# Two transformer layers with routed experts: first-chunk products ahead of the router product, and three experts' weights loaded from the sync queue

## What was changed

Two edits.

1. On TensorE and on the scalar engine `first_chunk` moves inside the body: on TensorE from the end of the body to the place ahead of the router product L983, on the scalar engine from the end of the body to the place behind the normalisation L716 and ahead of the copies L724 and L729. Both layers have it. GpSimd's part stays.
2. The scalar engine's `first_chunk` no longer loads experts 4, 5 and 6. The sync engine loads them right behind the shared weights, ahead of its wait for the slot list.

```diff
             def experts(l):
                 a, m = A[l.n], B[l.n]
                 load_shared(sp, l)
+                if l.n == 0:
+                    for e in range(4, E - 1):
+                        load_expert(sp, l, 4 * e, m.weights_in)
...
                                              ).then_inc(a.xn_ready.sem, 1)
+                    if 0 <= i - DRAIN < l.FC:
+                        first_chunk(l, i - DRAIN)
                     b = i
...
                         ins.then_inc(a.q_ready.sem, 1)
-                    if 0 <= i - DRAIN < l.FC:
-                        first_chunk(l, i - DRAIN)
                 loop(body)
...
                 nc.scalar.copy(m.midT_s[0:r, c], ps[0:r, 1, 0:GN]).then_inc(m.up_copied.sem, 1)
-                if l.n == 0 and c in (1, 3, 5):
-                    load_expert(act, l, 4 * (4 + c // 2), m.weights_in)
...
                         ins.then_inc(a.cross_done.sem, 1)
+                    if 0 <= i - DRAIN < l.FC:
+                        first_chunk(l, i - DRAIN)
                     b = i - 5
...
                         ins.then_inc(a.pT_done.sem, 1)
-                    if 0 <= i - DRAIN < l.FC:
-                        first_chunk(l, i - DRAIN)
                 loop(body)
```

## What the kernel has to compute

```python
x = x + tanh(g_xattn[0]) * L0_xattn(layernorm(x), ctx, mask, ...)
x = x + tanh(g_ffn[0])   * L0_ffn(layernorm(x), router, w1, w3, w2, ws1, ws3, ws2)
x = x + tanh(g_xattn[1]) * L1_xattn(layernorm(x), ctx, ...)
x = x + tanh(g_ffn[1])   * L1_ffn(layernorm(x), Wr, rb, W1, W2, W3, Ws1, Ws2, Ws3)
# L0_ffn: scores = x @ router; each token goes to one of 8 experts (layer one: two of 8)
#   routed = (silu(x @ w1[e]) * (x @ w3[e])) @ w2[e], gated
#   shared = (silu(x @ ws1) * (x @ ws3)) @ ws2, for every token
```

## Where the time went without the edit

| what | us |
|---|---|
| runs, median of 3 (lowest to highest) | 916.05 (915.63 to 919.41) |
| profiled execution, its own time | 910.04 |
| its span, first to last instruction | 908.3 |
| TensorE busy in the span | 849.1 (93%) |
| vector engine, scalar engine, GpSimd busy | 375.2, 293.0, 176.1 |

### One profiled run, no edit

One profiled execution on the slowest core, in us unless ns is written; L12 is line 12 of the kernel. 1 busy time (PEld: TensorE's weight loads), 2 busy tenths in 40 slices (PEclk: granted clock), 3 DMA queues, 4 the chain that ended last, 5 costly groups with the idle time before them and its releaser, 6 DMA issues.

```text
span 908.3 us, 12851 instructions
## 1 busy us (share of the span) xinstructions
PE 849.1 (93%) x3908; PEld 595.2 (66%) x3908; DVE 375.2 (41%) x1361; ACT 293.0 (32%) x693; POOL 176.1 (19%) x202
## 2 busy tenths in 40 slices
PE   7999997999998999999959999989989999999994
PEld 6787784556555667667647888755746666666652
DVE  3799986251112222222246766658111111111127
ACT  2777763221101221221214555532012222222220
POOL 4111101122000222222121010012103333333221
PEclk9999999999999999999979999999799999999998
DMA  7466563503001110112056474400001111111126
GB/s 199 103 191 193 157 221 123 189 0 119 1 0 41 35 35 24 35 36 75 18 138 194 151 228 142 155 21 1 24 6 47 42 46 47 41 47 47 42 64 202
DMA packets 49163, 79.13 MB, mean 87 GB/s; under 512 B 5734, under 2 KB 31852, under 8 KB 49100
## 3 DMA queue, kind: packets, MB, share of 16 engines
q1 hardware_dynamic: 21552, 31.42, 12.0%
q10 hardware_dynamic: 21644, 31.40, 10.4%
q0 software_dynamic: 5904, 15.50, 5.8%
HBM read 65.43 MB, written 12.87 MB: 86 GB/s over the span
## 4 chain that ended last, share of the span: by engine, by line
PE 76%; DVE 3%; issue 2%; DMA 2%; ACT 2%; ACTq 1%; POOL 0%; SPq 0%; DVEq 0%; POOLq 0%
PE ps L1147 25%; PE ps L1162 13%; PE ps L1096 9%; PE ps L1074 6%; PE ps L1033 4%; PE ps L1170 4%; PE ps L918 2%; PE ps L970 2%; PE ps L995 2%; PE ps L1001 1%; PE ps L1049 1%; DMA work<-returned 1%; PE ps L1131 1%; PE ps L961 1%; PE ps L948 1%
## 5 line engine op out<-in xcount | busy, mean ns | idle before, releaser
L1147 PE MATMUL ps<-expert_weights,work 128*128 x616 | 232.6, 527 | 1.1 <-issue 0.9
L1147 PEld LDWEIGHTS ps<-expert_weights,work 128*128 128x128 f32 x616 | 114.2, 193 | 85.1 <-issue 54.5
L1162 PE MATMUL ps<-expert_weights,work 128*128 x532 | 128.2, 383 | 1.6 <-ACT work L821 1.6
L1162 PEld LDWEIGHTS ps<-expert_weights,work 128*128 128x128 f32 x532 | 99.1, 190 | 39.3 <-issue 25.3
L1779 POOL DMA_INDIRECT returned<-work,ints x56 | 55.2, 986 | 280.5 <-PE ps L1131 228.1
L821 ACT COPY work<-ps 128x512 f32<-128x512 f32 x56 | 32.8, 585 | 211.7 <-PE ps L1170 211.7
L1639 DVE TENSOR_TENSOR work<-work,ps 128x512 f32<-128x512 f32 x35 | 24.1, 687 | 134.8 <-PE ps L1147 134.8
L1636 DVE SCALAR_TENSOR_TENSOR work<-ps,work 128x352 f32<-128x352 f32 x42 | 24.5, 584 | 87.6 <-ACT work L814 66.9
L1726 POOL TENSOR_TENSOR x_stream<-x_stream,layer_constants 112x256 f32<-112x256 f32 x32 | 25.0, 780 | 182.1 <-DVE expert_weights L1320 170.9
L1770 POOL DMA_INDIRECT work<-xn_rows,ints x41 | 39.9, 972 | 104.6 <-PE ps L1131 73.8
L1624 DVE COPY work<-ps 128x256 f32<-128x256 f32 x56 | 23.8, 424 | 82.2 <-PE ps L1162 82.2
(11 more groups left out here) (297 smaller groups left out, 1287.2 us busy)
## 6 DMA issues: line engine op xcount, KB each, us to landing
expert_weights<-in_L_ffn_W_dram ACTq DMA_DIRECT2D x24, 512.0 KB, 4.8
work<-in_ctx_dram SPq DMA_DIRECT2D x32, 336.0 KB
expert_weights<-in_L_ffn_w_eDF_dram ACTq DMA_DIRECT2D x14, 704.0 KB, 5.0
expert_weights<-in_L_ffn_w_eFD_dram ACTq DMA_DIRECT2D x7, 640.0 KB, 6.9
xn_rows<-expert_weights ACTq DMA_DIRECT2D x32, 112.0 KB, 1.9
work<-returned SPq DMA_DIRECT2D x16, 224.0 KB, 3.2
expert_weights<-mask_rows SPq DMA_DIRECT2D x16, 164.1 KB, 3.6
work<-returned SPq DMA_DIRECT2D x16, 112.0 KB, 3.1
```

The lines of the kernel that those rows point to most:

```text
L1147: ins = mm(ps[:, 2 * half + h, 0:l.FH], m.gT[:, u % 2, k], w.rearrange("p a f -> p (a f)"), start=(k == 0), stop=(k == KD - 1))
L1162: ins = mm(ps[:, 7, 0:D], m.midT[0:r, c], w, start=(c == 0), stop=(c == l.FC - 1))
```

## On the chip

Run time went down by 1.6%.

The changed kernel took 902.12 us (median of four runs, 899.89 to 905.56) beside 916.08 us for the kernel before (915.63 to 919.41): a ratio of 0.9843 with a 95% interval from 0.9804 to 0.9882, that is 10.8 to 18 us faster. Two later comparisons gave 0.9852 (0.9821 to 0.9882) and 0.9883 (0.9834 to 0.9931). The forecast was 904.6 us, between 901.5 and 909. The sign and the place are right, and so is the size by these medians; by the traces the gain is smaller. Two of the forecast's terms are wrong, and the traces show which.

What follows compares the result with a forecast made beforehand. TensorE, busy 93% of the span, was taken as the bound, losing time where it stalls or runs slowly. Layer zero's 10.7 us plus layer one's 0.8 made 11.5 us off the 916.05 us median: 904.6 us, range 901.5 to 909.

Steps and rivals of the forecast that it cites:

- the removed stalls: Layer zero's last bodies: four router-product stalls (7.69 us), 0.21, overlap 0.64 and half clock 3.40 go, 11.94 us in sum.
- The bank wait: Layer zero: chunks 3, 4 and 5 wait some 0.3 us each for the scalar engine's copy, 0.9 us added.
- The logits wait: End of layer zero's last bodies: the first shared product waits for the logits copy, 0.55 us lost.
- the rank product: Layer zero: its 0.19 us wait goes, since the routing does not start a chunk later.
- Layer zero: Its last bodies gain 10.7 us: 11.94 + 0.19 - 0.9 - 0.55.
- The loads: Twelve DMA issues move to the sync engine at zero cost; far end 1 to 4 us if stores land late.
- Layer one: Four chunks in bodies 15 to 18 gain 0.8 us; stalls in bodies 19 and 20 and the slow L1074 stay.
- (a): Rival: half clock stays in the last bodies although stalls are short, costing 3.40 us: 908.0 us; chance 0.08.
- (b): Rival: stores wait for most of the sync queue's backlog, TensorE loses some 3.7 us: 908.3 us; chance 0.07.
- (e): Rival: as (b), with the backlog moving at 177 GB/s until 172, slower than before: 930 us; chance 0.03.
- (c): Rival: the routing hangs on the last logits, 3.1 us more at the rank product: 907.7 us; chance 0.04.
- (d): Rival: the bank wait costs what the stall did, so nothing is won: 914 to 918 us; chance 0.04.

Runs made afterwards that it cites:

- e1: The kernel before, unchanged, profiled a second time on the same chip; its profiled span was 912.0 us.
- e9: The kernel before, unchanged, profiled a third time; its profiled span was 913.7 us.
- e5: Changed kernel with GpSimd's product in layer zero's first shared group cut to one column of 448; profiled span 905.4 us.
- e6: Changed kernel with the scalar engine's silu ahead of the normalisation and TensorE's chunk waiting for the copy only before its second half; profiled span 901.7 us.
- e2: Kernel before with only the three expert loads moved to the sync queue, chunks left in place; median 905.31 us, ratio 0.9876.
- e3: Kernel before with only the chunks moved ahead of the router product, expert loads left on the scalar engine; median 911.1 us, ratio 0.9928.
- e4: The changed kernel, unchanged, run and profiled again; median 904.46 us.
- e12: Changed kernel with e6's edits in layer zero and layer one's chunks back behind the router product; median 903.04 us, ratio 0.9859.

## Afterwards

### Why the prediction was right, point by point

- **What bounds the kernel, and the removed stalls: right.** All 7.69 us ahead of the router product in layer zero are gone, the 0.21 too, and with them both chunks at the lower clock. That each of the two long stalls costs a chunk at half clock holds in two traces of three (3.40 us, and 2.92 in e1): in e9 one of them has no slow chunk behind it, and the term is 1.45 us (4.70 - 3.25).
- **The bank wait: right in kind, short in size.** Forecast 0.9 us; measured 0.36 + 0.47 + 0.47 = 1.30, and the turn starts 0.2 us late in two bodies (150.40, where the router product at 149.89 has the turn follow after 0.32 elsewhere). The step that failed is the walk along the scalar engine: it took the copy as bound to the chunk's end, and granted the silu "about 1.1 us of room" behind a normalisation that would be there in time. The normalisation waits for the vector engine's scale (2.48 us of idle), and e5 and e6 show the ring through GpSimd's product that sets it. Without it the stretch is 26.55 us; the forecast said 26.8, the changed kernel has 27.74.
- **The logits wait and the rank product: right.** From the last router product to the first shared product 0.83 us (158.82 to 159.65), forecast 0.93; the rank product waits for nothing.
- **Layer zero: 9.94 us measured, 10.7 forecast.** The ring's 1.18 us (e5) are more than the difference.
- **The loads: right that they cost nothing, silent on what they earn.** The prediction costed the two parts together. e2 and e3 part them: the loads' move is worth 8.4 us in layer zero by itself, the order 1.5 on top. That a load on the scalar queue delays a store behind it there it read from the earlier trace rows; what this does to the next body's normalisation only e3 shows.
- **Layer one: +0.8 forecast, 0.4 lost.** The first shared product begins 1.08 us earlier (21.67 us behind the point, 22.75 before), and in two executions of three the group runs at full clock, 5.43 instead of 7.12. But there the rank product waits 1.37 us for the vector engine, which the slow group had covered, and the last product ahead of the table and the table itself take 14.0 us instead of 11.7, being longer at the lower clock; in the third, e4, the group itself takes 8.06. The failed sentence is "After the rank product everything keeps its order and its distance, so nothing downstream gives it back": order it keeps, but not its clock. With the order undone the column is back at 86.25 us (e12). Why the clock falls at one place or the other is not shown.
- **The stretch between the layers: forecast unchanged, 2.4 us longer on average, cause open.** All eleven traces with the loads moved or the chunks moved have 408.1 to 412.3 us there, the three before 405.2 to 408.2. The difference lies where the clock falls. At one such place two of the three before are as slow as the changed kernel (7.95 us), and the forecast was summed on the third. The table product ahead of it is slow in eight of the eleven and in none of the three, which hints at an effect of the change and doesn't show it.
- **The rivals.** (a) no: 1.00 from 145 to 150. (b) and (e) no: the normalisation's wait is ended by the scale, not by a store, and the loads run at 383 GB/s; the mechanism itself is real, as e3 shows on the scalar queue. (c) no: no wait ahead of the rank product. (d) no.
- **The number.** 11.5 us off the median gave 904.6. By the traces the sum is off by 0.8 in layer zero and 1.2 in layer one, both to one side, and the spans differ by 6.6 us; the medians differ by 14.0, 12.0 and 10.4 us. That the forecast lies so close is in part luck: what it overlooked and what the medians have beyond the traces cancel.

### What to carry to other kernels

When two parts of a change remove the same stall, cost each alone: here the plain move of twelve DMA issues to another engine's queue did most of the work (8.4 of 9.9 us), and a DMA that a store queues behind can cost more than its issue time (e3). Ahead of writing down a wait as a copy's length, follow the engine's order back to what its earlier instruction waits for; a ring through two or three engines sets a pace that no single row shows. Time won ahead of a wait whose other side didn't move isn't won: layer one's 1.1 us came back as a wait and as half clock. And before a difference is put down to a change, look at the same place in a second trace of the kernel before: here a stretch that seemed slowed by the change was as slow there.

### What the runs showed of the hardware

- A vector instruction on 128x5 or 128x6 numbers took 0.89 to 1.06 us instead of 0.17 when GpSimd's product of 128x448 was running, and ended 0.02 to 0.03 us behind it, in four bodies of the changed kernel (at 136.71, 142.38, 147.07 and 151.51; 0.46 left over at 152.42 in e6, none in e5). The other way round GpSimd's product took 3.13 to 4.32 us, instead of 1.14, beside a vector instruction of 4.42, and ended 1.0 us behind it.
- The same stall of 2.5 to 2.7 us was followed by a chunk at 1.2 GHz in two traces of the kernel before and by one at 2.4 in the third; a stall of 2.37 us in e3 by products at full speed, one of 1.07 and 0.47 by a slow chunk (4.94 us). Length of the stall alone doesn't tell.
- A store of 112 KB behind an expert load on its own queue landed after 6.5 us, and held the next body's normalisation for 3.48 us (e3); beside a load on another queue the median was 4.4 us, and nobody waited.
